# A recurrent network's products over twice the columns, and a convolution that waits for fewer evictions

**Profile.** The page is one execution under the profiler, slowest core; times in us unless marked ns, Lnnn a source line. Parts: engine busy times, 40 slices in busy tenths (PEclk is TensorE's granted clock), DMA queues, the critical chain, the costliest instruction groups (busy, mean ns, idle before and its releaser), DMA issues. The chain is left out here.

```text
span 6349.9 us, 110983 instructions
## 1 busy us (share of the span) xinstructions
PE 5463.9 (86%) x33257; PEld 3201.7 (50%) x33257; DVE 4925.6 (78%) x13603; ACT 2446.9 (39%) x5722; POOL 872.3 (14%) x894
## 2 busy tenths in 40 slices
PE   6565667776589999999999999999999888877868
PEld 3221237555444444444444444444444588866757
DVE  6798998897688888888888888888888544466653
ACT  3323220002145555554554545555555322233333
POOL 0000000561111111111111111112111000002000
PEclk8787885788599999999999999999999755588989
DMA  0000000000021211122112121221211000000000
GB/s 9 0 0 0 0 17 2 4 4 1 17 57 43 57 43 49 54 54 57 43 43 57 43 57 46 55 57 43 57 43 47 19 4 4 4 6 6 0 12 6
DMA packets 193614, 177.97 MB, mean 28 GB/s; under 512 B 36770, under 2 KB 187236, under 8 KB 192740
## 3 DMA queue, kind: packets, MB, share of 16 engines
q1 hardware_dynamic: 188516, 170.40, 9.9%
q0 software_dynamic: 4608, 1.48, 0.3%
HBM read 146.71 MB, written 25.09 MB: 27 GB/s over the span
## 5 line engine op out<-in xcount | busy, mean ns | idle before, releaser
L1721 PE MATMUL me_kv<-me_weight,me_table 128*128 128x484 f32 x4096 | 2074.8, 588 | 0.0
L1992 DVE SCALAR_TENSOR_TENSOR me_weight<-me_d_bank,me_raw 128x484 f32<-128x484 f32 x2048 | 1343.2, 656 | 438.5 <-PE me_d_bank L1712 183.5
L1892 ACT ACTIVATE me_raw<-me_e_bank 128x484 f32<-128x484 f32 x2048 | 1172.4, 573 | 1175.1 <-PE me_e_bank L1704 1152.1
L1721 PEld LDWEIGHTS me_kv<-me_weight,me_table 128*128 128x128 f32 x4096 | 704.3, 190 | 232.5 <-ACT me_kvT L1925 42.1
L1704 PE MATMUL me_e_bank<-me_mov_e,me_pick_e 120*128 120x484 bf16 x2048 | 759.4, 371 | 25.9 <-DMA me_mov_e<-me_seconds 10.9
L1712 PE MATMUL me_d_bank<-me_mov_d,me_pick_d 128*128 128x484 bf16 x2048 | 756.7, 370 | 0.4 <-DVE me_weight L1992 0.3
L1712 PEld LDWEIGHTS me_d_bank<-me_mov_d,me_pick_d 128*128 128x128 bf16 x2048 | 202.8, 99 | 636.4 <-issue 482.9
L1704 PEld LDWEIGHTS me_e_bank<-me_mov_e,me_pick_e 120*128 120x128 bf16 x2048 | 199.3, 97 | 476.7 <-issue 388.2
L2269 PE MATMUL rc_sum<-rc_a,rc_w 128*128 128x16 bf16 x11568 | 353.8, 174 | 43.3 <-issue 32.6
L2269 PEld LDWEIGHTS rc_sum<-rc_a,rc_w 128*128 128x128 bf16 x11568 | 346.7, 104 | 60.4 <-issue 38.5
L1675 POOL TENSOR_TENSOR me_shift<-me_lowest,me_log_total 121x4 f32<-121x4 f32 x64 | 13.7, 214 | 2585.6 <-ACT me_log_total L1914 2585.6
(11 more groups left out here) (646 smaller groups left out, 9159.7 us busy)
## 6 DMA issues: line engine op xcount, KB each, us to landing
me_mov_e<-me_firsts SPq DMA_DIRECT2D x512, 181.5 KB
me_mov_e<-me_seconds SPq DMA_DIRECT2D x512, 45.4 KB
me_table<-in_memory SPq DMA_DIRECT2D x32, 512.0 KB, 3.9
me_firsts<-me_staged SPq DMA_DIRECT2D x192, 60.5 KB
me_seconds<-me_staged SPq DMA_DIRECT2D x192, 60.5 KB
gw_src_rows<-src_table,gw_src_at POOLq DMA_INDIRECT x144, 2.4
gt_dst_i<-in_L_ffn_edge_index SPq DMA_DIRECT2D x1, 1024.0 KB, 4.9
gt_src_i<-in_L_ffn_edge_index SPq DMA_DIRECT2D x1, 1024.0 KB, 7.5
```

The costliest lines, as they stand in the source:

```text
L1721: ins = nc.tensor.matmul(kv[:, b % 2, 0:TK], table[:, c, :], weight[:, c % 4, :], start=(c == 0), stop=(c == CHUNKS - 1))
L1892: nc.scalar.activation(raw[:, c % 4, :], e_bank[:, c % 2, 0:TK], ACT.Exp).then_inc(exped, 1)
L1992: nc.vector.scalar_tensor_tensor(out=weight[:, c % 4, :], in0=d_bank[:, c % 2, 0:TK], scalar=15.5, in1=raw[:, c % 4, :], op0=ALU.is_le, op ...
```

**Old kernel.**

| what | before |
|---|---|
| time, median of 3 (lowest to highest) | 6346.51 us (6343.84 to 6350.14) |
| the profiled execution: its own time, its span | 6351.68 us, 6349.9 us |
| TensorE busy, VectorE busy, ScalarE busy | 86%, 78%, 39% |
| mean granted TensorE clock over the span | 0.876 of full speed |
| recurrent network, 5020 to 5535 us: mean granted clock | 0.54 |
| the same stretch: busy TensorE, VectorE, ScalarE | 450.88, 250.14, 146.38 us |

**Computes.**

```python
def _L2_attn_ref(x, W_ih_0, W_hh_0, b_ih_0, b_hh_0, W_ih_1, W_hh_1, b_ih_1, b_hh_1, fc_w, fc_b):
    def _rnn_layer(inp, W_ih, W_hh, b_ih, b_hh):            # hidden size 256
        pre = jnp.einsum('bsi,hi->bsh', inp, W_ih) + (b_ih + b_hh)
        h0 = jnp.zeros((inp.shape[0], W_hh.shape[0]), dtype=inp.dtype)

        def step(h, p_t):
            h = jnp.tanh(p_t + h @ W_hh.T)
            return (h, h)
        _, hs = jax.lax.scan(step, h0, jnp.swapaxes(pre, 0, 1))
        return jnp.swapaxes(hs, 0, 1)
    h = _rnn_layer(x, W_ih_0, W_hh_0, b_ih_0, b_hh_0)
    h = _rnn_layer(h, W_ih_1, W_hh_1, b_ih_1, b_hh_1)
    return h @ fc_w.T + fc_b

def _mamba_dir(xz, cw, cb, xpw, dtw, dtb, A_log, Dp):
    x, z = jnp.split(xz, 2, axis=1)
    x = jax.nn.silu(_causal_dw_conv(x, cw, cb))              # 4 taps, for each channel by itself
...
    return _selective_scan(x, delta, A, Bm, Cm, Dp, z)       # z gates the result at the end
```

**Patch.** In Mamba, VectorE's convolution waits for eight evictions instead of sixteen, which are those of x. In the recurrent network, the PSUM tiles of the stage become parts of one tile, and each product of a step reads its 16 columns twice, by an access pattern of stride 0, and writes them to two places: the columns of its step, as before, and 16 spare columns of the same bank (352 to 367) that nothing reads. The number of products and of weight loads stays.

```diff
@@ mamba, VectorE
             for d in range(2):
                 done = 16 + 24 * d
-                dve.wait_ge(evacuated, 16)
+                dve.wait_ge(evacuated, 8)
@@ rnn
-        sum0, sum1 = s.ps("sum0", [P, 2, BANK]), s.ps("sum1", [P, 2, BANK])
-        final = s.ps("final", [TP, 4, BANK])
+        every = s.ps("every", [P, 8, BANK])
+        sum0, sum1, final = every[:, 0:2], every[:, 2:4], every[0:TP, 4:8]
+        SPARE = KC * S * B
@@ rnn, TensorE, step
                     for m in range(KC):
+                        at = BANK * bank + S * B * m + B * t
+                        apart = SPARE - S * B * m - B * t
+                        both = every[:].rearrange("p q n -> p (q n)")[:, at:at + 2 * apart] \
+                            .rearrange("p (two n) -> p two n", two=2)[:, :, 0:B]
                         for k in range(KC):
                             for w_part in range(PARTS - part):
-                                ins = nc.tensor.matmul(columns(bank, m, t), w[:, w_part, k, P * m:P * m + P],
-                                                       parts[:, part, k], start=False, stop=(part == PARTS - 1),
+                                ins = nc.tensor.matmul(both, w[:, w_part, k, P * m:P * m + P],
+                                                       parts[:, part, k].unsqueeze(1).to_broadcast([P, 2, B]),
+                                                       start=False, stop=(part == PARTS - 1),
                                                        skip_group_check=True)
@@ rnn, TensorE, turn
-                        step(sum0[:, buf], w0, t, a0[:, (S * buf + t + 1) % 2], S * c + t, lead0, tanh0,
+                        step(buf, w0, t, a0[:, (S * buf + t + 1) % 2], S * c + t, lead0, tanh0,
                              split0).then_inc(summed0, 1)
...
-                            step(sum1[:, 1 - buf], w1, t, a1[:, (S * (1 - buf) + t + 1) % 2], S * (c - 1) + t,
+                            step(3 - buf, w1, t, a1[:, (S * (1 - buf) + t + 1) % 2], S * (c - 1) + t,
                                  lead1, tanh1, split1).then_inc(summed1, 1)
```

**After the run.** Change in run time: -0.23%.

The change takes 6340.35 us (median of 13 runs) against 6351.97 us of the kernel before beside it: a ratio of 0.9977, 95% interval 0.9968 to 0.9986. That is 14.6 us less (8.9 to 20.3), about half of the 28.5 us forecast. The ratio is estimated over all of these runs and is not the quotient of the two medians, which differ by 11.6 us. The profiled execution spans 6331.1 us, 18.8 us under the one of before.

The account below looks back on a forecast made before the run. The prediction took the recurrent stage as bound by the chain step, tanh, split, step on three engines, not TensorE's throughput. From 6346.5 us, less 6.5 (convolution) and 24 (clock), plus 2 (wider columns), it reached 6318 us, range 6284 to 6342.

Parts of the forecast that it names:

- the steps gain nothing from the clock: Recurrent network: the step's pace is the same at half and full clock, so doubling its columns gains nothing directly.
- the chain of tanh, splits and semaphores: Recurrent network: step, tanh, split, next step on three engines bound the stage, not TensorE's throughput.
- 32 columns cost about 2 us at half clock: Recurrent steps: 32 columns need 26.7 ns against 25.6 ns of a backlog, about +2 us in all.
- both layers' input products halve with the clock: Input products between steps, 1.67 us (layer 0) and 2.73 us (layer 1) per chunk at half clock, shorten at full clock.
- the 48 us that a full clock throughout was to give back: Both layers' input products, 97 us over 22 chunks at half clock, would give back about 48 us at full clock.
- the clock is up for about half of the inputs: Recurrent network: steps with 32 columns stream twice as much, raising the clock for about half the inputs; about -24 us.
- the 24 us forecast: Recurrent network: gain expected from input products with the clock up for about half of them.
- the convolution's earlier start saves 6.5 us: Mamba: VectorE's convolution, held back by the gate's evictions until 179.5 us, could start on x alone at 173.0; about -6.5 us.

**Why the forecast had the way right and the size wrong.**

The forecast was 6318 us, 28.5 us less than before; measured were 14.6 us less (ratio 0.9977, interval 0.9968 to 0.9986). Two terms of its sum failed: the earlier convolution saved 0.5 us instead of 6.5, and the input products of the network's layer 0, which were to run faster with the clock, gave back 1.5 us instead of about 9.

The main cause of the gain is TensorE's clock in the recurrent network, and what it shortened are the input products of layer 1: from 59.9 to 43.1 us in all, of 20.3 us that the network lost. With the doubled columns alone, and the convolution as before, the program took 0.9968 of its time (0.9958 to 0.9978) and layer 1's input products 43.4 us. With only half of a step's products doubled, in the same PSUM tile, the mean granted clock was 0.59 instead of 0.86 and these products took 58.7 us: the gain goes with the clock.

- **That the steps gain nothing from the clock: right.** With 32 columns 72 products started in 2 us at half clock and 74 at full clock. What sets their pace instead, the chain of tanh, splits and semaphores that the forecast named or the start of one product after another, no run here separates.
- **That 32 columns cost about 2 us at half clock: no sign of it.** Where layer 0 runs alone at half clock, a step takes 1.29 us with 16 columns and with 32. Without the input products the network's span is 2 us shorter with the change, not longer.
- **That both layers' input products halve with the clock: right for layer 1, wrong for layer 0, the larger mis-sized term within the network.** Layer 1's took 2.75 us at half clock and 1.42 at full clock. Of the 48 us that a full clock throughout was to give back, 18 were layer 0's (half of 1.67 us in each of 22 chunks; 1.67 is the length of their row, whose end is modelled, and the next product started 1.48 us after the first). These products read x at 968 bytes from one column to the next, and took 1.39 us a chunk at full clock and 1.48 at half clock. When they read neighbouring columns instead, which gives the network other inputs, they took 0.70 us at full clock. So the clock's gain there was 1.5 us in all. A sign was in the trace of before: at half clock four of layer 1's f32 products took 1.24 us (5336.70 to 5337.94 us), layer 0's four, as wide, 1.48 us. In the Trainium skill, SBUF — State Buffer, section Door 1: The DMA port swizzle, a note on lines of 16 bytes says that "each access that crosses to a new line pays a penalty"; the two times of 1.39 and 0.70 us agree.
- **That the clock is up for about half of the inputs: near, in part by luck.** 13 of layer 1's 22 ran near 1.42 us, 9 near 2.75. The slow ones are the first, and those behind the eight returns of the loop over the chunks, where TensorE stood idle for about 3.5 and 1.9 us and the clock fell to 0.50. That the pause lets it fall is read from the trace; no kernel without the pause was tried. The forecast expected the clock to fall among the steps instead. It did that too (a stretch of 2 us with steps alone, 72 products started in it, ran at 0.50), but none of layer 1's slow groups stands behind such a fall. The errors partly cancel: of the 24 us forecast, 15 for layer 1 and 9 for layer 0, the inputs gave 16.8 and 1.5, together 18.3.
- **That the convolution's earlier start saves 6.5 us: wrong, the step that failed outright.** Counted from the first eviction of x, it did start 6.5 us earlier, and ended 0.5 us earlier. The forecast looked at VectorE, which indeed had nothing else to do, and put no cost on GpSimd, which was building a mask until 180.5 us in the kernel before. The old wait for the gate had by chance kept the convolution off it nearly to the end. Run together, the convolution's first two operations took 5.63 and 7.69 us instead of 2.24 and 4.25. With the mask made after the convolution and nothing else changed, they took 2.23 and 4.25 us and the convolution ended 6.8 us sooner; ScalarE's evictions of the gate still ran beside it, so they are not the cause. The two engines seem to have taken turns: two of the selects that build the mask and the two operations took 13.6 us together, where their times alone add up to 14.2. The sign was here too: before, the first operation took 3.06 us in the first of Mamba's two directions, where GpSimd's last microsecond overlapped it, and 2.24 in the second. In the Trainium skill, GPSIMD Engine Reference, section Key points, it says that GpSimd shares its SBUF interfaces with VectorE, with contention for VectorE's instructions in a 2-port mode or with two SBUF inputs. The second operation reads two SBUF tiles, and its 7.69 us agree; the first reads one and was slowed as well, and in which mode it ran no run here shows.

Put together for the two profiled executions: the network is 20.3 us shorter, 18.3 of it in the input products, the convolution 0.5, and the rest of the program 2.0 us longer, which gives the 18.8 us between their spans; this lies inside the measured interval (8.9 to 20.3). The 2.0 us are not shown to be the change's: from the convolution's end to the first scan lie 62.8 us in the trace of the kernel before and 66.4 us in the trace of the kernel with the doubled columns alone, whose Mamba has the same instructions. So a single pair of traces is good to a few microseconds and no better.

**What to carry to other kernels.**

Before work is started earlier, look at what all other engines do in the stretch that it moves into, GpSimd above all: a wait that seems idle may keep two engines off each other, and work that takes turns gains nothing from an early start. Before a faster clock is counted on, check in the rows whether the products concerned are faster at full clock at all; nearly the same duration at both levels says that something else, here a strided operand, sets their pace. Where the pace of small products does not follow the clock, spare columns in them can be free, as they were here from 16 to 32, and what they buy is the time of the wide products between the steps.

**What the runs showed of the hardware that was not expected.**

- GpSimd's affine select on 96 x 4096 bf16 and VectorE's f32 operations on 128 x 3872 slow one another: VectorE's from 2.24 to 5.63 us and from 4.25 to 7.69 us, GpSimd's slowest select from 3.83 to 5.57 us. Two of each took 13.6 us together and would take 14.2 us one after the other.
- f32 products over 176 columns that lie 968 bytes apart did not follow TensorE's clock (1.48 us for four at half clock, 1.39 at full clock); over neighbouring columns they took 0.70 us at full clock and up to 1.33.
- Steps of 24 bf16 products with 128 x 128 weights took 1.29 us at half clock with 32 columns as with 16.
